# Packed transposes of the block probabilities and gated three-product matmuls in an attention and feed-forward kernel

## What was changed

It has four parts. Wo and the base feed-forward weights are loaded once and split once, during `head`, into a rounded part and a remainder; `output` and `feed` then make three fp32r products for each of their four chunks, the third in functions of its own (`output_low`, `feed_low`) after the left operand's remainder has been formed on POOL. The gates ga and gb no longer multiply the weights: VectorE multiplies each product by them and then adds the residual. The block probabilities stay in one tile `css`, with 32, 64 or 80 columns a head by the number of the tile, so that one 128-column transpose takes four, two or one head; rounds fall from 4 to 1, 2 or 4 for tiles 0 to 1, 2 to 5 and 6 to 7. The compressed values are copied to other partitions for that by DMA, and the selected values are accumulated in the same PSUM bank. Last, the orders of calls and banks are new in every step function (`slot` of TensorE is shown).

```diff
+def head_width(t):
+    return 32 if t < 2 else 64 if t < 6 else CS
+def rounds_of(t):
+    return 1 if t < 2 else 2 if t < 6 else 4
...
 # TensorE
-                for j in range(4):
-                    mm = pe_.transpose(dst[0:rows, j, :], csp[:, NC * j + g, 0:rows], ident)
+                if r >= rounds_of(t):
+                    return
...
+                wide, rows = (P, P) if w < CS else (CS, NSEL + blocks_seen(t))
+                for k in range(4):
+                    at = wide * (4 * r + k)
+                    mm = pe_.transpose(dst[0:rows, k, :], css[:, at:at + rows], ident)
                 mm.then_inc(tc_full, 1)
...
 def output(seg, b, t, chunks=range(NC)):
-                    mm = pe_.matmul(ps[:], aT[:, c, :], wo_s[:, c, :], start=(c == 0), stop=(c == NC - 1))
+                    pe_.matmul(ps[:], aT_hi[:, c, :], wo_hi[:, c, :], start=(c == 0), stop=False)
+                    pe_.matmul(ps[:], aT_hi[:, c, :], wo_lo[:, c, :], start=False, stop=False)
+def output_low(seg, b, t, chunks=range(NC)):
+                    pe_.wait_ge(alo_ok, NT * b + t + 2)
+                    mm = pe_.matmul(ps[:], aT_lo[:, c, :], wo_hi[:, c, :], start=False, stop=(c == NC - 1))
...
 def feed(seg, b, t, chunks=range(NC)):
-                        pe_.matmul(ps[:], h2T[:, c, :], wbt_s[:, c, :], start=(c == 0), stop=False)
+                    pe_.matmul(ps[:], h2_hi[:, c, :], wbt_hi[:, c, :], start=(c == 0), stop=False)
+                    pe_.matmul(ps[:], h2_hi[:, c, :], wbt_lo[:, c, :], start=False, stop=False)
+def feed_low(seg, b, t, chunks=range(NC)):
+                    pe_.matmul(ps[:], h2_lo[:, c, :], wbt_hi[:, c, :], start=False, stop=False)
+def feed_up(seg, b, t):
+                pe_.matmul(ps[:], zT[:, :], wb_s[:, :], start=False, stop=True).then_inc(full, 1)
...
 # TensorE, slot: the order
                 output(seg, b, t, [1, 2, 3])
+                output_low(seg, b, t, [0, 1, 2, 3])
                 project(seg, b, t, "Q", 0, [0, 1, 2, 3])
                 window_scores(b, s, 1)
-                project(seg, b, t, "K", 1, [0])
+                project(seg, b, t, "K", 1, [0, 1])
+                transpose_rot(seg, b, t, Ta, "QT", ra, 1)
                 transpose_window(b, s, 0)
-                project(seg, b, t, "K", 1, [1])
-                transpose_rot(seg, b, t, Ta, "QT", ra, 1)
...
 # ScalarE
             def copy_out(b, t):
                 act.wait_ge(pvc_done, 4 * (NT * b + t) + 5)
+                act.activation(aT_hi[:], ps_o[:], ACT.Copy).then_inc(ahi_ok, 1)
                 act.activation(aT[:], ps_o[:], ACT.Copy).then_inc(o_done, 1)
+            def split_h2(seg, b, t):
+                act.activation(h2_hi[:], h2T[:], ACT.Copy).then_inc(h2hi_ok, 1)
...
 # GpSimd
-            def scale_out(b):
-                    gp.tensor_tensor(wo_s[:, c, :], wo_s[:, c, :], gbc[:, 0, :], ALU.mult).then_inc(wo_ok, 1)
-            def scale_feed(b):
-                    gp.tensor_tensor(wbt_s[:, c, :], wbt_s[:, c, :], gbc[:, 1, :], ALU.mult).then_inc(wf_ok, 1)
+            def lower_a(b, t):
+                gp.tensor_tensor(aT_lo[:], aT[:], aT_hi[:], ALU.subtract).then_inc(alo_ok, 1)
+            def lower_h2(b, t):
+                gp.tensor_tensor(h2_lo[:], h2T[:], h2_hi[:], ALU.subtract).then_inc(h2lo_ok, 1)
...
 # VectorE, residual
-                dve.tensor_tensor(x1[:], ps[:], xc[:, t % 2, :], ALU.add).then_inc(done, 1)
+                dve.tensor_tensor(x1[:], ps[:], gbc[:, 0, :], ALU.mult).then_inc(done, 1)
...
+                dve.tensor_tensor(x1[:], x1[:], xc[:, t % 2, :], ALU.add).then_inc(x1_ok, 1)
...
 # VectorE, final
-                dve.tensor_tensor(t1[:], ps[:], x1[:], ALU.add).then_inc(done, 1)
+                dve.tensor_tensor(xc[:, t % 2, :], ps[:], gbc[:, 1, :], ALU.mult).then_inc(done, 1)
+                dve.tensor_tensor(xc[:, t % 2, :], xc[:, t % 2, :], x1[:], ALU.add).then_inc(f_ok, 1)
...
 # SyncE, batch
-                    load_out()
-                    load_feed()
```

More of the change, by code:

```diff
@@ L80 @@
 SILU_STEPS = 3
-C_UNITS = 3
-GUARD_STEPS = 3 + 6 + 5 + 8 + 1
+C_UNITS = 2
+GUARD_STEPS = 3 + 6 + 6 + 8 + 1
 SETUP_V = GUARD_STEPS + 2
-SETUP_G = 6
+SETUP_G = 5
+REPLICAS = 6
 CS_STEPS = 9
@@ L151, in blocks_seen, with rounds_before, values_through, value_strip @@
     return (t + 1) * (P // CB)
-def t_spare(t, g):
-    return t > 0
+def head_width(t):
+    return 32 if t < 2 else 64 if t < 6 else CS
+def rounds_of(t):
+    return 1 if t < 2 else 2 if t < 6 else 4
+def rounds_before(T):
+    per = [rounds_of(t) for t in range(NT)]
+    return T // NT * sum(per) + sum(per[:T % NT])
+def values_through(k):
+    b, r = divmod(k, rounds_before(NT))
+    t = max(u for u in range(NT) if rounds_before(u) <= r)
+    return 4 * (NT * b + t) + (r - rounds_before(t) + 1) * 4 // rounds_of(t)
+def value_strip(t):
+    return divmod(NSEL + t * (P // CB), 32)
 def program(nc, x, wqkv, wo, wbt, wa, wb, cT, wmod, bo, bg, rb, wcomp, pe, pet, wg, const, gscr, out):
@@ L162, in sb, with sb_shared @@
             return ctx.enter_context(nc.sbuf_tensor(name, shape, dt))
+        def sb_shared(name, low_name, shape):
+            full = sb(name, shape)
+            return full, nc.alloc_sbuf_tensor_at(low_name, shape, F32R, offset=nc.sbuf_base - 4 * int(np.prod(shape[1:])))
         def sem(name):
@@ L290, in program @@
         d_scr = sem("d_scr")
-        d_gbc = sem("d_gbc")
+        d_gbc = [sem(f"d_gbc{i}") for i in range(3)]
         d_out = sem("d_out")
+        d_cv = sem("d_cv")
         d_wqkv = [sem(f"d_wqkv{j}") for j in range(3)]
@@ L390, in load_xc @@
                 if T > 1:
-                    sp.wait_ge(r_ok, R_STEPS * (T - 2) + 2)
+                    sp.wait_ge(d_out, 16 * T)
                 sp.dma_start(xc[:, t % 2, :], x[b, t * P:(t + 1) * P, :]).then_inc(d_xc[t % 2], 16)
             def load_gates(b):
[L396 to L399, removed]
+                if b:
+                    sp.wait_ge(xb_ok, NT * b + 1)
+                else:
+                    sp.wait_ge(d_scr, 16 * 3)
+                for i in (2, 0, 1):
+                    if b and i < 2:
+                        sp.wait_ge(*m_done_at("loop", b - 1, ("Y", "F")[i], NT - 1))
+                    sp.dma_start(gbc[:, i, :], gscr[i, b, :].partition_broadcast(P)).then_inc(d_gbc[i], 16)
             def load_out():
@@ L428, in _, with spread_values @@
             sp.wait_ge(*m_full_at("pro", 0, "MODT2", 0))
+            def spread_values(b):
+                sp.wait_ge(cv_done, b + 2)
+                for k in range(2):
+                    sp.dma_start(cv_two[64 * k:64 * k + 64, :], csv[0:64, :]).then_inc(d_cv, 16)
+                for k in range(4):
+                    sp.dma_start(cv_four[32 * k:32 * k + 32, :], csv[0:32, :]).then_inc(d_cv, 16)
             def batch(b, a):
                 for s in range(1, NT):
+                    if a:
+                        load_xa(NT * b + NT + s - 2, b + 1, s)
+                    if s == 1:
+                        spread_values(b)
                     if s > 1:
                         load_xc(NT * b + s, b, s)
-                    if a:
-                        load_xa(NT * b + NT + s - 2, b + 1, s)
                 if a:
@@ L554, in compress @@
                     pe_.wait_ge(s_done, QUADS * ba + quad(0, 1) + 2)
-                    for k in range(2):
-                        pe_.matmul(strip[k], pew[:, 0:per], pe_s[:, :], start=True, stop=False, skip_group_check=True)
+                    for k in range(3):
+                        at = NSEL if k else 0
+                        pe_.matmul(ps_cv[32 * k:32 * k + 32, :], pew[:, at:at + 32], pe_s[:, :], start=True, stop=False,
+                                   skip_group_check=True)
                 for t in tiles:
-                    if t == half - 1:
+                    if t == NT - 1:
                         pe_.wait_ge(*m_done_at(seg, b, "V", NT - 1))
[L560 to L565, removed]
+                    k, row = value_strip(t)
+                    off = NB - 8 - row
+                    pe_.matmul(ps_cv[32 * k:32 * k + 32, :], blkw[:, off:off + 32], v_s[:, t, :], start=False,
+                               stop=(t in (5, 7)), skip_group_check=True)
             def importance(ba):
@@ L628, in transpose_window, with transpose_cs @@
                 mm.then_inc(tw_full, 1)
[L630 to L635, removed]
-                else:
[L637 to L643, removed]
-                for j in range(4):
-                    mm = pe_.transpose(dst[0:rows, j, :], csp[:, NC * j + g, 0:rows], ident)
+            def transpose_cs(b, t, r):
+                if r >= rounds_of(t):
+                    return
+                T = NT * b + t
+                if t:
+                    pe_.wait_ge(s_done, QUADS * b + 3 * t + 4)
+                else:
+                    pe_.wait_ge(tw_done, 8 * (T + 1) + 1)
+                pe_.wait_ge(tc_done, rounds_before(T) + r + 1)
+                pe_.wait_ge(cs_norm, 2 * T + 3)
```

(87 more changed lines are left out.)

524 lines of the change are left out of this document (279 added, 245 removed).

## The program it belongs to

```python
h = layernorm(x) * (1 + ca) + sa
q, k, v = rope(h @ Wq), rope(h @ Wk), h @ Wv
# three attentions per head: 64 compressed blocks of 16 tokens (causal by block),
# 16 selected tokens (two best blocks, 8 tokens each), and a causal window of 128 tokens
g = softmax(h @ Wg + bg)                       # three gates per token
att = g[0] * out_comp + g[1] * out_sel + g[2] * out_win
x = x + ga * (att @ Wo + bo)                   # ga: one row of 512 per batch element
h = layernorm(x) * (1 + cb) + sb
# base product, shared low-rank pair, and 6 routed low-rank experts of which 2 are kept
x = x + gb * (h @ base_W.T + base_b + lora(h)) # gb: one row of 512 per batch element
```

## Baseline

| what | value |
|---|---|
| time, median of 3 | 2272.89 us (2268.36 to 2275.06) |
| span of the profiled execution | 2265.8 us (its own time is not listed apart from the three above) |
| PE busy | 2108.9 us, 93% of the span |
| DVE busy | 1698.7 us, 75% |
| ACT busy | 1331.8 us, 59% |
| POOL busy | 792.1 us, 35% |
| chain that ended last | PE 57%, DVE 26%, ACT 7%, issue 6%, POOL 3%, DMA 1% |
| the same chain, its first lines | PE L719 9%, PE L651 7%, PE L684 5%, ACT L1093 5% |
| DMA | 89.66 MB, mean 40 GB/s |

### Profiler output for the unedited kernel

The page is one execution under the profiler, slowest core; times in us unless marked ns, Lnnn a source line. Parts: engine busy times, 40 slices in busy tenths (PEclk is TensorE's granted clock), DMA queues, the critical chain, the costliest instruction groups (busy, mean ns, idle before and its releaser), DMA issues.

```text
span 2265.8 us, 49116 instructions
## 1 busy us (share of the span) xinstructions
PE 2108.9 (93%) x17948; PEld 1398.6 (62%) x17948; DVE 1698.7 (75%) x4741; ACT 1331.8 (59%) x4706; POOL 792.1 (35%) x780
## 2 busy tenths in 40 slices
PE   6989999999999999999999999999999999997887
PEld 3656666566665666656665666656666566664454
DVE  4667777777876887777887777777787688776775
ACT  2346666656664665656665665655666566565554
POOL 2433333433334333333343333343333333333121
PEclk9999999999999999999999999999999999998999
DMA  6110000200011000110002000020001100021000
GB/s 219 55 34 25 20 29 29 70 30 29 24 49 55 25 20 30 52 47 29 29 24 75 29 19 26 29 70 29 29 25 52 52 25 20 29 52 38 20 21 19
DMA packets 49022, 89.66 MB, mean 40 GB/s; under 512 B 6888, under 2 KB 6888, under 8 KB 48784
## 3 DMA queue, kind: packets, MB, share of 16 engines
q1 hardware_dynamic: 37520, 68.95, 9.9%
q10 hardware_dynamic: 11264, 17.57, 2.1%
HBM read 69.68 MB, written 16.83 MB: 38 GB/s over the span
## 4 chain that ended last, share of the span: by engine, by line
PE 57%; DVE 26%; ACT 7%; issue 6%; POOL 3%; DMA 1%; SPq 0%; DVEq 0%; POOLq 0%; ACTq 0%
PE ps_m L719 9%; PE ps_o L651 7%; PE ps_m L684 5%; ACT pw L1093 5%; DVE ps_s L1632 4%; PE ps_s L645 4%; PE ps_m L523 4%; PE ps_m L525 4%; PE ps_m L524 4%; PE ps_t L627 4%; DVE wmax L1637 3%; PE ps_m L701 3%; PE ps_s L603 2%; DVE cden L1692 2%; DVE pT L1660 2%
## 5 line engine op out<-in xcount | busy, mean ns | idle before, releaser
L1093 ACT ACTIVATE pw<-ps_s,wmax 128x128 f32<-128x128 f32 x1024 | 359.1, 379 | 241.1 <-DVE wmax L1637 240.1
L523 PE MATMUL ps_m<-w_hi,h_hi 128*128 128x512 f32 x768 | 368.1, 479 | 4.0 <-DVE h_lo L1763 1.4
L1103 ACT ACTIVATE pw<-pw,wden 128x128 f32<-128x128 f32 x1024 | 313.8, 401 | 6.5 <-DVE wden L1647 6.1
L525 PE MATMUL ps_m<-w_hi,h_lo 128*128 128x512 f32 x768 | 303.6, 395 | 0.0
L524 PE MATMUL ps_m<-w_lo,h_hi 128*128 128x512 f32 x768 | 303.6, 395 | 0.0
L684 PE MATMUL ps_m<-wo_s,aT 128*128 128x512 f32 x512 | 259.3, 628 | 6.4 <-ACT v_s L1058 3.7
L719 PE MATMUL ps_m<-wbt_s,h2T 128*128 128x512 f32 x512 | 252.2, 612 | 0.0
L1127 ACT ACTIVATE pT<-ps_s 80x512 f32<-80x512 f32 (+6 forms) x224 | 133.0, 594 | 182.2 <-PE ps_s L645 171.5
L1093 ACT ACTIVATION_READ_ACCUMULATOR pw<-ps_s,wmax 128x1 f32 x1024 | 224.6, 219 | 0.0
L1658 DVE COPY_PREDICATED pT<-keep_prev,ps_t 128x512 f32<-128x512 uint32 x224 | 163.8, 731 | 52.9 <-PE ps_t L627 51.5
L1345 POOL TENSOR_TENSOR css<-css,cm 128x256 f32<-128x256 f32 (+7 forms) x128 | 110.9, 887 | 258.6 <-DVE cm L1684 258.6
(11 more groups left out here) (196 smaller groups left out, 4219.5 us busy)
## 6 DMA issues: line engine op xcount, KB each, us to landing
xa<-x_in SPq DMA_DIRECT2D x65, 256.0 KB, 2.9
xc<-x_in SPq DMA_DIRECT2D x64, 256.0 KB, 2.7
out<-t ACTq DMA_DIRECT2D x64, 256.0 KB, 2.1
wo_s<-wo_in SPq DMA_DIRECT2D x8, 1024.0 KB, 9.3
wbt_s<-wbt_in SPq DMA_DIRECT2D x8, 1024.0 KB
gbc<-gate_rows SPq DMA_DIRECT2D x24, 256.0 KB, 5.2
pw<-wmod_in SPq DMA_DIRECT2D x3, 1024.0 KB, 8.0
pT<-wmod_in SPq DMA_DIRECT2D x3, 1024.0 KB, 9.2
```

Of the source, the lines that this page charges most:

```text
L523: pe_.matmul(ps[:], h_hi[:, c, :], w_hi[:, col, c, :], start=(c == 0), stop=False)
L525: mm = pe_.matmul(ps[:], h_lo[:, c, :], w_hi[:, col, c, :], start=False, stop=(c == NC - 1))
L1093: ins = act.activation(pw[:, hw, :], ps_w[:, j, i, 1, :], ACT.Exp, bias=wmax[:, hw:hw + 1], accum_out=wden[:, 0, hw:hw + 1])
L1103: act.activation(pw[:, hw, :], pw[:, hw, :], ACT.Copy, scale=wden[:, 2, hw:hw + 1]).then_inc(wn_ok, 1)
```

## Measured

New time over old: 0.9757, so faster.

The kernel takes 2213.31 us (median of 5, 2210.89 to 2229.21) against 2272.89 us before: 59.6 us less. The ratio of the means is 0.9757 with a 95% interval of 0.9729 to 0.9785, or 49 to 62 us less. The forecast was 2173 us, so the change gave about six tenths of what was expected. Measured again beside the experiments, the kernel before took 2273.6 to 2274.9 us, so medians of different measurements compare to about 2 us.

A forecast was written before the change was run, and what follows sets the result against it. The prediction took TensorE to bound the loop: its stream gets about 126 us shorter, about 110 of that in the loop, of which 90 counted, plus some 10 from emptying, about 100 us less. Predicted 2173 us, range 2130 to 2222.

The forecast's parts named there:

- 16 us less for TensorE: In the loop, each of 7 elements saves 16 us of TensorE, about 110 us, of which 90 is taken.
- in the loop TensorE bounds the kernel: TensorE was busy 248.35 of 260 us, so time taken from its stream should shorten the span nearly one for one.
- the allowance of 20 us for VectorE: In the loop, 90 of about 110 us saved is taken, as VectorE already makes 26% of the chain of waits.
- The products: Three fp32r products in place of float32 save TensorE 0.165 us a chunk, 84 us over 8 chunks in 64 tiles.
- The packed transposes: Rounds of four probability transposes fall from 32 to 18 per element; 112 fewer at 0.44 us give 49 us.
- VectorE's passes: Two more 512-column passes a tile at 0.68 us add 87 us, leaving VectorE 87% busy in the loop.
- The strongest rival of the forecast: All 87 us of VectorE's passes land on the chain, TensorE's saving counts only 72 us: about 2288 us; slower had 0.05.
- ScalarE's copies: On ScalarE, the new copies and the saved round copies about cancel.
- GpSimd's remainders: On GpSimd, forming the remainders runs beside other products; no time was given for it.
- the forecast's 10 us from emptying the pipeline: The emptying part, not bound by TensorE, gives little beyond the loop's saving, some 10 us.

## Review

### Why the change gave 60 us and not 100

**The main cause.** TensorE's work got shorter by about as much as forecast, but only about half of a repeating step is set by TensorE, and a part came back as new cost. A step of the loop (the work from one tile's block scores to the next tile's, here tile 4 of the third element) is cut in two where TensorE starts the first window values. With the products put back to plain float32 the step took 1.41 us more (32.66 against 31.25 us), and with the packing of tiles 2 to 5 undone 0.85 us more (32.10). Together that is 2.26 us a step, but the step fell by 1.04 only, from 32.29 to 31.25. So 1.22 us was paid back: 0.56 for changes between matmuls over 56 and over 128 rows, 0.47 in the first half of the step, and 0.19 (the rest of the sum, nearly all of it in the second half) that no run assigns. TensorE's own busy time in the step fell by 1.56 us (31.18 to 29.62), as its idle time rose by 0.52. The shortest whole element of the loop took 260.6 us against 268.2 before, 7.6 us less; the forecast had 16 us less for TensorE and counted on 13.

**The step that failed** is "in the loop TensorE bounds the kernel", taken over a 260 us stretch, and with it the allowance of 20 us for VectorE. The busy share was an average over two halves. In the second half TensorE is busy 15.65 of 15.75 us, and savings shorten it. In the first half TensorE had 1.0 us of idle time already. Its time is set by block scores, VectorE's mask of them and the window scores; then by chains that reach VectorE's rotation of Q within 0.1 us of each other, the maxima and exponentials (8.67 us after the start of the block scores they release the window weights) and the output product followed by the residual; and from the rotation on by 7.39 us of VectorE's work without a gap, as long before the change as after it. Before the change the exponentials released the weights at 8.63 us and the Q product let the rotation start at 9.15; after it the rotation started at 9.04. The 0.11 us between them is all that this half gained (16.54 to 16.43 us) from products shorter by 0.66 in the forecast. Leaving VectorE's new pass out of the residual left it at 16.44, leaving out 1.29 us of its merges made it 16.36, leaving out ScalarE's second copy 16.33, and leaving out those merges and that copy together 16.25.

**The products, forecast 84 us:** about right. With float32 products the kernel took 2289.53 us against 2213.31, 76 us more, and both halves grew with it. It also shows that the shorter products were needed for the change to pay at all: without them the kernel, packed transposes included, was 16 us slower than the kernel before measured beside it (2273.55).

**The packed transposes, forecast 49 us for all tiles, 28 for tiles 2 to 5:** the price of a round was right (0.42 us measured, 0.44 forecast), and unpacking tiles 2 to 5 cost 39 us in the median, more than its 0.83 to 0.88 us a slot explains. No run tests the rounds of tiles 0 and 1. What the forecast left out is that the new layout also cuts the rows of the following product, in tiles 0 to 5, from 72 to 112 down to 24 to 64. Making these products over all 128 rows took 12 us off the median and 0.56 us off the slot.

**VectorE's passes, 87 us, of which the forecast let 20 at most count:** right for most slots, not for all. The rise of VectorE's busy time is 95 us, and the first half of tile 4's slot did not move when the residual's pass was taken out. The slot of tile 2 fell by 0.55 us and the step from tile 7 to the next element by 1.3 us, an estimate of 13 us in all. The strongest rival of the forecast, that all 87 us land on the chain, did not come true.

**ScalarE's copies, "about cancel":** right in sum (1331.8 and 1327.9 us busy), wrong in place. The second copy of the attention output stands ahead of the copy of V, and that frees the bank of the output product. The timelines of PE show the wait, before and after:

```profile
801.46 1.12 PE L684 MATMUL ps_m<-wo_s,aT 128*128 128x512 f32 x2 [0.16 <-ACT v_s L1058]
```

```profile
784.43 0.50 PE L729 MATMUL ps_m<-wo_hi,aT_hi 128*128 128x512 f32 x1 [0.65 <-ACT v_s L1149]
```

That is 0.49 us later, about what the first half is longer with float32 products (17.01 against 16.54). With the short products the same wait is nearly hidden behind VectorE's mask: taking the copy out gave 0.10 us in tile 4.

**GpSimd's remainders, "beside other products":** right for tile 4, not for tile 2, where TensorE waited 0.19 us for the remainder of the attention output and the first half grew from 16.46 to 16.66 us. With float32 products and no such remainder it was 16.05.

**The ends:** the forecast's 10 us from emptying the pipeline did not come. From the last element's first block scores to its last (181.6 and 181.1 us) the two kernels are alike, and the rest behind it took 47.9 and 51.6 us. In this part TensorE was busy 180.9 us before and 175.8 after, at a mean granted clock of 0.90 and 0.84, so a lower clock took a part of the saving; no run shows how much.

### What to carry to other kernels

Cut the repeating step at its hand-overs and read each part by itself: a share of 95% over a stretch can be 99% in one half and 94% in another, and in the second a saving on the busy engine may be worth next to nothing. Look there for a stretch in which another engine works without a gap. Before counting a packing as saved instructions, look at how many rows the matmuls behind it get, since a group over few rows between groups over all rows costs at each change. A copy whose time is made up elsewhere still delays whatever stands behind it in that engine's order; ask which buffer that frees.

### What the runs showed of the hardware that was not expected

**Rows of a matmul.** Groups over 56 rows between groups over 128 cost about 0.12 us at each change, at partition 0 as well as at partition 64; groups over 72 and 104 rows showed no such cost (0.24 and 0.25 us to the next group).

**The clock at the ends of an element.** After the change TensorE waits between the block scores of tile 1 and tile 2 of an element for the residual, which frees the bank for the transposes of K. In four of the first seven elements this wait was 2.0 to 2.9 us, where the kernel before had none above 1 us in that step, and the clock fell at it. The wait in the timeline of PE, and the stretches before, in and behind it (the number behind the five busy times is the granted clock):

```profile
964.57 1.00 PE L569 MATMUL ps_m<-cst,kr 128*128 128x128 f32 x4 [2.86 <-DVE x L1866]
```

```profile
939.40:964.50 25.10, 19.93 (x223) 14.54 (x222) 21.63 (x50) 16.21 (x60) 8.73 (x11) 1.00 0.24 75
964.50:975.00 10.50, 10.43 (x87) 8.10 (x88) 4.01 (x12) 3.33 (x7) 2.48 (x4) 0.51 0.00 0
975.00:984.40 9.40, 9.01 (x66) 6.28 (x64) 7.38 (x28) 2.55 (x9) 2.35 (x3) 1.00 0.02 6
```

0.51 is the lower of the two levels, 1.2 GHz in place of 2.4. The step from tile 1's block scores to tile 2's took 28.07 us here. In the seventh element, where the clock had fallen 1.9 us ahead of the step and this wait was 0.79 us, it took 23.59. Over the seven elements these steps sum to 13 us above seven times the shortest in the profiled execution (3.7 us before the change), and the mean granted clock of the span fell from 0.985 to 0.967. That is part of why the profiled execution is the slowest, and the kernel after varies more from run to run than the one before. The Trainium skill, "TensorE: Matmul & The Clock Gate", Part 1, has two levels and a fall after idle time. The trace agrees with the levels, and with the fall in these four elements; but in the kernel without the residual's pass one such wait of 2.4 us had no fall at it. The four executions without the last gate pass had mean granted clocks of 0.970 to 0.972, those of the kernel after 0.967 to 0.976; that the clock explains the 11 us between their medians was not shown.
